# A block of attention and routed experts: straight code for all batches, two expert blocks in a late turn, and a later fill of the region ends

**Profiler page.** One profiled execution on the slowest core, in us unless ns is written; L12 is line 12 of the kernel. 1 busy time (PEld: TensorE's weight loads), 2 busy tenths in 40 slices (PEclk: granted clock), 3 DMA queues, 4 the chain that ended last, 5 costly groups with the idle time before them and its releaser, 6 DMA issues.

```text
span 1404.5 us, 40496 instructions
## 1 busy us (share of the span) xinstructions
PE 1303.6 (93%) x13444; PEld 973.6 (69%) x13444; DVE 1175.1 (84%) x2664; ACT 907.6 (65%) x1575; POOL 810.6 (58%) x664
## 2 busy tenths in 40 slices
PE   4489999999999999999999899999999999877997
PEld 1256677777777667777777677777777777666997
DVE  4669999999999989999999899999999898543543
ACT  2456677676767667767677676767766666444664
POOL 2444465666666666666565657575757555443444
PEclk9999999999999999999999999999999999998999
DMA  2232221111111121212111212121212001234442
GB/s 57 54 74 58 58 62 37 47 43 44 48 47 43 44 42 47 48 35 49 41 50 35 49 41 54 32 55 41 55 32 56 26 21 55 66 100 138 131 126 66
DMA packets 138393, 77.45 MB, mean 55 GB/s; under 512 B 93721, under 2 KB 131758, under 8 KB 138176
## 3 DMA queue, kind: packets, MB, share of 16 engines
q1 hardware_dynamic: 131520, 57.58, 18.2%
q0 software_dynamic: 6656, 17.12, 3.5%
HBM read 34.96 MB, written 19.25 MB: 39 GB/s over the span
## 4 chain that ended last, share of the span: by engine, by line
PE 54%; DVE 21%; issue 15%; ACT 3%; POOL 3%; DMA 1%; DVEq 1%; SPq 1%; POOLq 0%; ACTq 0%
PE ps_s L1146 15%; PE ps_o L1328 10%; PE ps_o L1331 9%; DVE rest L1007 7%; PE ps_s L1220 5%; PE ps_m L1156 4%; PE ps_m L1252 3%; PE ps_s L1208 3%; PE ps_s L1210 2%; DVE qs L801 2%; DVE qs L802 1%; DVE qn L787 1%; DVE v_hl L794 1%; DVE ss L778 1%; DVEq L280 1%
## 5 line engine op out<-in xcount | busy, mean ns | idle before, releaser
L638 ACT ACTIVATE probs<-ps_s 128x1024 f32<-128x1024 f32 x512 | 523.7, 1023 | 216.3 <-PE ps_s L1146 215.2
L1007 DVE TENSOR_TENSOR rest<-probs 128x1024 bf16<-128x1024 f32 x512 | 638.5, 1250 | 11.7 <-issue 8.2
L1328 PE MATMUL ps_o<-v_hl,probs 128*128 128x129 bf16 x4096 | 521.5, 221 | 13.1 <-DVE rest L1007 5.0
L1146 PE MATMUL ps_s<-q_T,k_T 128*128 128x512 f16 x2048 | 528.3, 381 | 4.9 <-DMA q_T<-qs 3.8
L1331 PE MATMUL ps_o<-v_hl,rest 128*128 128x129 bf16 x4096 | 520.4, 220 | 0.0
L1328 PEld LDWEIGHTS ps_o<-v_hl,probs 128*128 128x128 bf16 x4096 | 397.8, 98 | 110.1 <-DVE rest L1007 35.4
L1331 PEld LDWEIGHTS ps_o<-v_hl,rest 128*128 128x128 bf16 x4096 | 401.2, 98 | 46.9 <-issue 0.3
L491 POOL TENSOR_TENSOR o_sum<-o_raw 128x256 f32<-128x256 f32 x128 | 141.1, 1102 | 272.3 <-ACT o_raw L684 271.6
L1146 PEld LDWEIGHTS ps_s<-q_T,k_T 128*128 128x128 f16 x2048 | 190.0, 100 | 130.8 <-DMA q_T<-qs 4.3
L486 POOL TENSOR_TENSOR rq<-zz,power 128x10 f32<-128x10 f32 x64 | 182.0, 2844 | 56.9 <-DVE zz L780 56.9
L497 POOL TENSOR_TENSOR o_all<-o_sum,o_rin 128x256 f32<-128x256 f32 x128 | 132.5, 1035 | 6.2 <-POOL o_sum L491 1.0
(11 more groups left out here) (173 smaller groups left out, 1592.6 us busy)
## 6 DMA issues: line engine op xcount, KB each, us to landing
q_T<-routed_rows SPq DMA_DIRECT2D x72, 194.0 KB, 2.4
x_in<-in_L_attn_x_dram SPq DMA_DIRECT2D x66, 64.0 KB, 2.1
x_res<-in_L_attn_x_dram SPq DMA_DIRECT2D x64, 64.0 KB
pay<-mod_rows SPq DMA_DIRECT2D x64, 64.0 KB, 3.2
pj_in<-n_L_ffn_expert_proj_dram SPq DMA_DIRECT2D x8, 256.0 KB, 4.0
fc_sb<-in_L_ffn_expert_fc_dram SPq DMA_DIRECT2D x8, 256.0 KB, 4.1
routed_rows<-filler SPq DMA_DIRECT2D x8, 194.0 KB, 3.0
rows_f<-mod_rows SPq DMA_DIRECT2D x8, 192.0 KB, 3.3
```

Of the source, the lines that this page charges most:

```text
L638: a.activation(probs[:, k % RING, :], ps_s[:, k % 2, :, :].rearrange("p k n -> p (k n)"), ACT.Exp).then_inc(s_exp, 1)
L1007: v.tensor_tensor(rest[:, s % RING, :], pr, top(pr), ALU.subtract).then_inc(s_rest, 1)
L1146: last = te.matmul(ps_s[:, s2 % 2, jc, :], k_T[:, kp, part, ch * P:(ch + 1) * P], q_T[:, kp, half, h, :], start=(part == 0), stop=(part == 1))
L1328: te.matmul(o, top(probs[:, s1 % RING, :])[:, cols_], vv, start=(jj == 0 and jc == 0 and it % 2 == 0), stop=False, skip_group_check=True)
```

**Timings so far.**

| | before |
|---|---|
| median time | 1407.32 us (1407.16 to 1409.05) |
| profiled execution | 1406.63 us, span 1404.5 us |
| TensorE busy | 1303.6 us (93%) |
| VectorE busy | 1175.1 us (84%) |
| ScalarE busy | 907.6 us (65%) |
| GpSimd busy | 810.6 us (58%) |

**Reference program.**

```python
mod = (silu(c) @ wmod).reshape(8, 6, 1, -1)          # sa, ca, ga, sb, cb, gb
h = layernorm(x) * (1 + ca) + sa
x = x + ga * attn(h)     # layer norm; q, k, v; l2norm of q and k, times 4 each;
                         # softmax(q k^T) v; times Wout; layer norm
h = layernorm(x) * (1 + cb) + sb
logits = h @ router_w.T                              # 8 experts, argmax of softmax
u = square(relu(h @ expert_fc[e]))                   # 128 -> 512
x = x + gb * (u @ expert_proj[e].T)                  # 512 -> 128, e: the token's expert
```

**Modification.** The sweep is unrolled for all batches, so every batch number is a constant, and the waits that stood only in the unrolled batches now stand in all of them. A late turn has two blocks (slots 2 and 5) in place of three (slots 1, 4 and 6); the loop of blocks alone begins with block 13. The fillers are written before block 36 is loaded, in place of block 25. One wait of TensorE in batch 0 is bounded by NT and not NT + 1.

```diff
         def sweep(eng, macro):
 
-            for m in range(TB):
-                macro(0, 0, m)
-            with eng.Fori(0, NB // 2 - 1) as i:
-                for par in (1, 0):
-                    for m in range(TB):
-                        macro(eng.snap(2 * i + (2 - par)), par, m)
-            for m in range(TB):
-                macro(NB - 1, 1, m)
+            for b in range(NB):
+                for m in range(TB):
+                    macro(b, b % 2, m)
             for m in range(HT + 3):
                 macro(NB, 0, m)
...
-            return {n: (3 * (M - NT) - 2 + k,) for k, n in enumerate((1, 4, 6))}.get(s, ())
-
-        TAIL_LAST = 3 * (HT + 2)
+            return {n: (2 * (M - NT) - 1 + k,) for k, n in enumerate((2, 5))}.get(s, ())
+
+        TAIL_LAST = 2 * (HT + 2)
...
-            sp.wait_ge(f_m2, FILL_STEPS)
-            ends = nc.values_load_multi_w_load_instructions(
-                fill_i[0:1, :], engines=[mybir.EngineType.SP], min_val=0, max_val=E * CAP - P)[1]
-            for e in range(E):
-                sp.dma_start(rows_dram[bass.ds(ends[e], P), :], filler[:]).then_inc(f_fill, 16)
+            def fill_ends():
+
+                sp.wait_ge(f_m2, FILL_STEPS)
+                ends = nc.values_load_multi_w_load_instructions(
+                    fill_i[0:1, :], engines=[mybir.EngineType.SP], min_val=0, max_val=E * CAP - P)[1]
+                for e in range(E):
+                    sp.dma_start(rows_dram[bass.ds(ends[e], P), :], filler[:]).then_inc(f_fill, 16)
+
             for j in range(TAIL_LAST + 1, NBLK):
+                if j + LD_AHEAD == J1 - BR:
+                    fill_ends()
                 if j + LD_AHEAD == J1:
                     sp.wait_ge(f_m2, M2_STEPS)
...
-                finish_at(M, 1)
+                finish_at(M, 2)
...
                 finish_at(M, 4)
+                finish_at(M, 5)
...
-                            wait(pe, s_hT, min(M + 9, NT + 1))
+                            wait(pe, s_hT, min(M + 9, NT))
```

**Estimate beforehand.** It took TensorE to bound the attention stage and a chain through all engines the late turns. Minus 5.4 (stops), minus 9 (fill) and minus 1 (plus 12 blocks, minus 13 turns) made about minus 15: 1392 us, between 1385 and 1400.

**Outcome.** The kernel now needs 1.7% less time.

| | before | after |
|---|---|---|
| median time | 1407.24 us (1405.99 to 1409.05) | 1384.10 us (1383.14 to 1385.17) |
| span of the profiled execution | 1404.5 us | 1382.9 us |
| TensorE busy | 1303.6 us | 1295.5 us |

The ratio is 0.9832, with a 95% interval of 0.9817 to 0.9847: 23 us less. The forecast was 1392 us, between 1385 and 1400, so the direction held and the gain was half as large again as I said.

What follows compares the result with a forecast made beforehand.

Steps and rivals of the forecast that it cites:

- The stops at the loop's turns: Attention stage: TensorE's two stops of 2.4 and 3.0 us, 286 us apart, vanish in straight code; minus 5.4 us.
- TensorE sets the pace of the attention stage: Attention stage: TensorE, busy 294 of 300 us, is the limit; its two "issue" stops give minus 5.4 us.
- the constant waits which are added cost nothing: Attention stage: waits added by the unrolled batches should find their semaphores already there; priced at nothing.
- The fill moved to later: Fillers, after the down products: an 11.9 us TensorE stop shrinks to 3 us at block 30; minus 9 us.
- Six blocks in the last loop at 2.0 us each, plus 12 us: Loop at the end: six blocks moved there from the late turns cost 2.0 us each; plus 12 us.
- turns shorter by 13 us: Late turns: one block less shortens the last by 2 us, five others by some 2.2 each; minus 13 us.
- way to the other side: Whole kernel: turns keep length (plus 10 us), fill's stop stays whole, waits eat 5.4 us; 1417 us; slower: chance 0.03.
- The clock: Late turns: TensorE's clock, 0.80 in the last turn, is worth 1 or 2 us either way.

**Why the prediction was right in direction and too small.**

The main cause of the measured 23 us is the straight code of the attention stage, and in it the end of VectorE's register arithmetic for wait values. With the unrolling put into the kernel before and nothing else, it took 1380.7 us in place of 1407.0, 26.2 us less; with VectorE alone unrolled and all other engines still in the loop, it took 1390.0 us, 16.9 us less.

- **The stops at the loop's turns: right, and somewhat small.** The prediction took 5.4 us for two stops of TensorE in the attention stage, 5.4 of the 8.3 us that its own waits name from 480 to 1060 us. With all engines but VectorE unrolled these stops went, and the kernel took 5.9 us less. VectorE stood still at the same turns for 8.2 us, which the prediction did not count; with all engines in straight code some 8 us came at the two turns. The Trainium skill, in "Runtime: NRT & Kernel Launch", section "Instruction fetch mechanics", says that a taken branch to a target outside the two pages held makes the sequencer fetch before it can go on. The trace agrees: the branch takes 3.6 and 4.1 us on TensorE when it jumps back and 0.08 us when it falls through at the end.
- **TensorE sets the pace of the attention stage, so only its own named stops can be won: wrong, and the step that failed.** The term was 5.4 us and the straight code gave 26.2, so this left out 21 us. Some 17 us came evenly in all looped batches, away from the loop's turns. TensorE's busy time covers short pauses: over 250 us it read 246.8 us before and 248.6 after, while the matmuls rose from 2557 to 2603. The pauses were waits for VectorE's subtraction and ScalarE's copy, 49.7 us on the weight load in 830 us before and 28.5 after. So VectorE and ScalarE also set the pace, TensorE's weight load stopping 94 times for them before and 74 after. VectorE's sequencer ran 892 register additions of 0.04 us in that stretch to make its wait values, some of them between one operation and the wait of the next: in one slot, from a small operation to the next subtraction, it was 0.17 us with such an addition and 0.08 without. That VectorE's looped code cost 16.9 us is shown by the run in which it alone was unrolled; that it was the additions is read from the traces, as no run took them alone away.
- **That the constant waits which are added cost nothing held, as far as can be seen.** VectorE's waits rose from 703 to 1034 in the stretch, and the stage still became 25.5 us shorter. No run took them away, so a small cost of theirs is not excluded.
- **The fill moved to later: right in mechanism, 9 us forecast, 6.3 measured.** The move alone gave 1400.6 us against 1407.0. Moved later, the queue began the fillers without an unmet wait, with blocks loaded ahead, and the named wait of TensorE is 2.9 us, where the prediction let 3 stay. The term was mis-sized because it counted that wait and not the recovery: the steps between the down products there are 6.0 and 3.7 us against 2.0, 5.7 us in excess in place of 12.2, with TensorE's granted clock at 0.83 from 1280 to 1300 us.
- **Six blocks in the last loop at 2.0 us each, plus 12 us; turns shorter by 13 us: the first held by the traces, the second did not.** Blocks in the last loop follow each other every 2.1 us (seven steps from 1263.8 to 1278.7 us). The late turns were seen rightly as bound by a chain and not by TensorE, but that a block less takes 2.2 us out of the chain was assumed. Three turns took 34.0 us with three blocks in the kernel before and 35.3 with two after the change. Putting three blocks back into the changed kernel made it 10 us faster (1374.0 us), with the three turns at 35.5 us, so this part of the change is a loss. The prediction named this as its way to the other side, at plus 10 us, where its own 2.0 us for each of six blocks make 12.
- **Why the turns stayed as long.** In each turn the sends of both blocks stand on GpSimd ahead of a power operation that the attention's tail waits for, 0.7 to 1.2 us of issue and about 1 us of send each. With two blocks and the sends put behind the power operations the kernel took 1374.9 us and three turns took 27.5 us. This shows that the sends are on the chain and what their place costs, 8 us. That the new slots of the blocks rather than their number matter was not tried apart.
- **The clock: named, 1 or 2 us.** In the turns with two blocks it was 0.70 from 1220 to 1230 us, where TensorE had been idle for 0.27 to 0.33 of each ten us since 1190 us. No run isolates it.

The parts measured one by one give the whole within their intervals, of 2 to 3 us each: 26.2 less, 6.3 less, 10 more, together 22.5 us less, against 23.1 measured. The forecast took 21 us too little for the straight code, 3 us too much for the fill and 11 us too much for the turns; that leaves 7 of the 8 us between 1392 and 1384.

**What to carry to other kernels.**

Where wait values are computed in registers, look at the sequencer of the engine that others wait for, not at the one with the most busy time; unrolling that one engine alone tested it, and gave 16.9 of 26.2 us. Where TensorE shows nearly no idle time, as here with 246.8 of 250 us busy, count its matmuls per microsecond and read the waits of its weight load, since modelled ends cover short pauses. Before work is taken out of a turn that a chain bounds, find which piece of it stands on the chain: here two sends ahead of two small operations, and their order was worth 8 us, where one block less left three turns at 35.3 us against 35.5.

**What the runs showed of the hardware that was not expected.**

- A register addition on VectorE takes 0.04 us by the trace, and it isn't hidden when a short operation stands ahead of it and a wait behind it: in such a slot the straight code started the next operation 0.09 us sooner. The Trainium skill, in "Advanced Engine Details and Errata", section "Sequencer Loop", says that other engine instructions can be read and queued while the sequencer works on a control instruction. The trace agrees as far as it goes: the additions were 37 us in 830 in all, more than twice the 16.9 us that VectorE's straight code gave back.
- The loop's branch took 3.6 and 4.1 us on TensorE's sequencer when it jumped back, and 0.08 us when it fell through; on the other engines its own record is 0.04 to 0.06 us each time, though VectorE then stood still for 8.2 us in two stops near the two jumps.
- A queue that loads six blocks ahead of the finished one lost its lead to eight issues, one every 0.5 us or so, and the reading of eight addresses: 8.5 us passed between the reading's start at 1281.6 us and the next load at 1290.15. TensorE had begun to transpose block 32 at 1281.6 us, and the last block loaded was 35, so counted by its transposes the lead was four blocks.
